# Pairwise field products on one Trainium2 core: order of the first loads, the weights' queue, and a wait ahead of the first store

## The chip, the cores and the metric

One core of one Trainium2 chip runs the program. The metric is the device time of one execution in microseconds; the kernel before takes 255.34 us, the median of three runs.

## The reference

The input is 512 rows of 40 fields of 64 numbers, and a 64 x 64 weight matrix. Each field is multiplied by the weights; then, for every pair of fields i < j (780 pairs), the projected field i is multiplied element by element with the plain field j. Everything is float32.

```python
xw = jnp.einsum('bfd,de->bfe', inputs, w)
p = xw[:, PAIR_I, :] * inputs[:, PAIR_J, :]
return p.reshape(B, -1)
```

The input is 5.24 MB, the output 102 MB.

## The kernel before

The 512 rows lie on 128 partitions, four consecutive rows on each, so a "tile" t is one of the four rows of each partition: 40 fields x 64 numbers, 10 KB a partition. All of x stays in SBUF (`x_sb`).

**Loads.** SP issues four loads of x (lines 98 to 102): the first 8 fields of the first tile ("early", 256 KB), the other 32 fields of it ("late", 1024 KB), the second tile (1280 KB), and the third and fourth together ("rest", 2560 KB). ScalarE issues two loads of the same 16 KB weights, one to each half of the partitions (line 225), before its first copy. POOL makes an identity matrix (lines 113 to 117).

**Projection.** TensorE turns two fields at a time (line 122), ScalarE copies the result from PSUM (line 196), TensorE multiplies with the weights (line 128), one half ("side") for even and one for odd fields, and ScalarE copies the projected fields to `xw_sb` (line 201). That is the path of the first 8 fields. The first projection waits for the first half of the weights, the next for the second half (line 138). The other 19 groups of 8 fields go a longer way (lines 151, 159, 167 on TensorE, 209, 213, 221 on ScalarE), in order and well ahead of their use.

**Products.** VectorE makes one product instruction for each field i of each tile (line 258): the projected field i, repeated, times fields i+1 to 39 of x. The first has 39 x 64 = 2496 numbers a partition, and each field after it 64 fewer. VectorE's first product waits for the early and the late load and for the first projected side (lines 241, 242, 249).

**Stores.** The fields of all tiles, 156 in order, are cut into 23 chunks by a list written out by hand:

```python
CHUNK_FIELDS = [1, 2, 3, 3, 4, 5, 9, 14, 4, 5, 6, 8, 15, 4, 5, 6, 8, 16, 4, 5, 6, 8, 15]
SLOTS = 4
```

Chunk c goes to buffer c % 4. When VectorE has finished a chunk, SP issues one store for it (lines 104 to 108); VectorE uses a buffer again once its store has landed (line 246). A pair is 256 bytes a row, so 32 KB for the 128 partitions: a chunk of 77 pairs is 2464 KB. SP issues all loads of x and all stores, on one queue and in order.

Each transfer of 128 partitions is cut into 128 pieces, one a partition, that are shared by the core's 16 DMA engines, 8 pieces each; the piece of the early load is 2 KB, of the late load 8 KB, of the rest 20 KB.

Of the kernel before, what the change touches and what calls it, by code (L numbers as in the profile page):

```python
# [11 lines left out]
GROUP = 8  # L12
EARLY_PART = 4
DMA_DONE = 16
LINE = 256

CHUNK_FIELDS = [1, 2, 3, 3, 4, 5, 9, 14, 4, 5, 6, 8, 15, 4, 5, 6, 8, 16, 4, 5, 6, 8, 15]
SLOTS = 4  # L20


def rec_pair_products(nc: bass.Bass, x: bass.AP, w: bass.AP, out: bass.AP):
    batch, fields, dim = x.shape
    tiles = batch // P
    groups = fields // GROUP
    row = fields * dim
# [21 lines left out]
    x_rows = x.rearrange("(p t) f d -> p (t f d)", t=tiles)  # L49
    out_rows = out.rearrange("(p t) c -> p (t c)", t=tiles)  # L50
    early = GROUP * dim

    with ExitStack() as ctx:
        def sbuf(name, shape):
# [5 lines left out]
        def sem(name):  # L60
            return ctx.enter_context(nc.semaphore(name))

        ident = sbuf("ident", [P, P])
        w_twice = sbuf("w_twice", [P, dim])
        x_sb = sbuf("x_sb", [P, tiles * row])
# [13 lines left out]
        w_landed = [sem("w_landed0"), sem("w_landed1")]  # L79
        x_first_early_landed = sem("x_first_early_landed")  # L80
        x_first_late_landed = sem("x_first_late_landed")
        x_second_landed = sem("x_second_landed")
        x_rest_landed = sem("x_rest_landed")
        first_turned = sem("first_turned")
        first_turned_copied = sem("first_turned_copied")
        first_projected = sem("first_projected")
# [9 lines left out]

        def sync_program(sp):
            sp.dma_start(x_sb[:, 0:early], x_rows[:, 0:early]).then_inc(x_first_early_landed, DMA_DONE)
            sp.dma_start(x_sb[:, early:row], x_rows[:, early:row]).then_inc(x_first_late_landed, DMA_DONE)

            sp.dma_start(x_sb[:, row:2 * row], x_rows[:, row:2 * row]).then_inc(x_second_landed, DMA_DONE)
            sp.dma_start(x_sb[:, 2 * row:tiles * row], x_rows[:, 2 * row:tiles * row]).then_inc(x_rest_landed, DMA_DONE)

            for c, pairs in enumerate(chunk_pairs):
                slot = c % SLOTS
                sp.wait_ge(chunk_ready, c + 1)
                sp.dma_start(out_rows[:, chunk_start[c] * dim:chunk_start[c + 1] * dim],
                             products[slot][:, 0:pairs * dim]).then_inc(slot_free[slot], DMA_DONE)
            for slot in range(SLOTS):
                sp.wait_ge(slot_free[slot], DMA_DONE * len(chunks[slot::SLOTS]))  # L110

# [6 lines left out]
        def tensor_program(pe):  # L118
            def turn_first_part(part):
                for k in range(EARLY_PART // PAIR):  # L120
                    at = (part * EARLY_PART + k * PAIR) * dim
                    last = nc.tensor.transpose(xT_ps[part][:, k, :], x_sb[:, at:at + P], ident[:, :])  # L122
                last.then_inc(first_turned, 1)

            def project_first_side(part, side):
                d_rows = slice(side * dim, (side + 1) * dim)
                for pair in range(EARLY_PART // PAIR):
                    last = nc.tensor.matmul(first_ps[:, side, pair * dim:(pair + 1) * dim],  # L128
                                            xT_sb[d_rows, part, pair, :], w_twice[d_rows, :], start=True, stop=True)
                last.then_inc(first_projected, 1)  # L130

            def first_group():
                turn_first_part(0)
                turn_first_part(1)

                pe.wait_ge(first_turned_copied, 1)
                for side, landed in enumerate(w_landed):
                    pe.wait_ge(landed, DMA_DONE)
                    project_first_side(0, side)
                pe.wait_ge(first_turned_copied, 2)  # L140

                for side in range(PAIR):
                    pe.wait_ge(first_ready, side + 1)
                    project_first_side(1, side)

            def turn(n):

                t, g = later_groups[n]
                for k in range(GROUP // PAIR):
                    at = t * row + (g * GROUP + k * PAIR) * dim  # L150
                    last = nc.tensor.transpose(xT_ps[n % 2][:, k, :], x_sb[:, at:at + P], ident[:, :])  # L151
                last.then_inc(turned, 1)

            def project(n):

                pe.wait_ge(turned_copied, n + 1)
                for side in range(PAIR):
                    d_rows = slice(side * dim, (side + 1) * dim)
                    last = nc.tensor.matmul(xwT_ps[n % 2][d_rows, :, :], w_twice[d_rows, :], xT_sb[d_rows, n % 2, :, :],  # L159
                                            start=True, stop=True)  # L160
                last.then_inc(projected, 1)

            def turn_back(n):

                pe.wait_ge(projected_copied, n + 1)
                for k in range(GROUP // PAIR):
                    last = nc.tensor.transpose(xw_ps[n % 2][:, k, :], xwT_sb[:, n % 2, k, :], ident[:, :])  # L167
                last.then_inc(turned_back, 1)

            def x_of_group(n):  # L170

                if n == 0:
                    pe.wait_ge(x_first_late_landed, DMA_DONE)
                elif later_groups[n] == (1, 0):
                    pe.wait_ge(x_second_landed, DMA_DONE)
                elif later_groups[n] == (2, 0):
                    pe.wait_ge(x_rest_landed, DMA_DONE)

            pe.wait_ge(ident_ready, 1)
            pe.wait_ge(x_first_early_landed, DMA_DONE)  # L180
            first_group()
            x_of_group(0)
            turn(0)
            for n in range(len(later_groups)):
                if n + 1 < len(later_groups):
                    x_of_group(n + 1)
                    turn(n + 1)
                project(n)
                if n > 0:
                    turn_back(n - 1)  # L190
            turn_back(len(later_groups) - 1)

        def scalar_program(act):
            def copy_first_turned(part):
                act.wait_ge(first_turned, part + 1)
                nc.scalar.copy(xT_sb[:, part, 0:EARLY_PART // PAIR, :],  # L196
                               xT_ps[part][:, 0:EARLY_PART // PAIR, :]).then_inc(first_turned_copied, 1)

            def copy_first_projected(part, side):
                act.wait_ge(first_projected, part * PAIR + side + 1)  # L200
                nc.scalar.copy(  # L201
                    xw_sb[:, part * EARLY_PART * dim:(part + 1) * EARLY_PART * dim].rearrange(
                        "p (pair side e) -> p side pair e", side=PAIR, e=dim)[:, side, :, :],
                    first_ps[:, side, 0:EARLY_PART // PAIR * dim].rearrange("p (pair e) -> p pair e", e=dim)
                ).then_inc(first_ready, 1)

            def copy_turned(n):
                act.wait_ge(turned, n + 1)
                nc.scalar.copy(xT_sb[:, n % 2, :, :], xT_ps[n % 2][:, :, :]).then_inc(turned_copied, 1)  # L209

            def copy_projected(n):
                act.wait_ge(projected, n + 1)
                nc.scalar.copy(xwT_sb[:, n % 2, :, :], xwT_ps[n % 2][:, :, :]).then_inc(projected_copied, 1)  # L213

            def copy_back(n):
                t, g = later_groups[n]
                act.wait_ge(turned_back, n + 1)
                if t > 0:

                    act.wait_ge(chunk_ready, group_last_chunk[(t - 1) * groups + g] + 1)  # L220
                nc.scalar.copy(xw_sb[:, g * GROUP * dim:(g + 1) * GROUP * dim].rearrange("p (k c) -> p k c", c=P),  # L221
                               xw_ps[n % 2][:, :, :]).then_inc(xw_ready, 1)

            for h, landed in enumerate(w_landed):
                act.dma_start(w_twice[h * dim:(h + 1) * dim, :], w).then_inc(landed, DMA_DONE)
            copy_first_turned(0)
            copy_first_turned(1)
            for part in range(GROUP // EARLY_PART):
                for side in range(PAIR):
                    copy_first_projected(part, side)  # L230
            copy_turned(0)
            for n in range(len(later_groups)):
                if n + 1 < len(later_groups):
                    copy_turned(n + 1)
                copy_projected(n)
                if n > 0:
                    copy_back(n - 1)
            copy_back(len(later_groups) - 1)
# [49 lines left out]
```

## Time and profile before

| | |
|---|---|
| median of three runs | 255.34 us (255.09 to 255.39) |
| the profiled execution's own time | 255.29 us |
| its span, first to last instruction | 254.0 us |
| mean rate of the DMA engines over the span | 424 GB/s |
| busy: VectorE, TensorE matmul, ScalarE | 218.8, 62.2, 33.4 us |

A span begins with the first instruction; all times in rows are microseconds from there. "SPq" and "ACTq" are instructions of SP's and ScalarE's sequencers that issue a DMA. "PE" is TensorE's matmul, "DVE" VectorE, "ACT" ScalarE. The DMA share is the mean busy share of the 16 DMA engines; a packet is counted where it begins, so short stretches can show more than 1. The time to landing of a DMA runs from its issue to the last of 16 steps of its semaphore, one from each engine.

### The profile page before, as it was taken

The numbers are of one execution on the slowest core, as the hardware profiler recorded it, in microseconds if no ns is written. First come the engines' busy times: TensorE is split into PE (matmuls) and PEld (weight loads), VectorE is DVE, ScalarE is ACT, GpSimd is POOL, SyncE is SP. The second block draws the span as 40 slices with busy tenths as digits, with TensorE's granted clock in tenths as the row PEclk, the third lists the DMA queues.
The fourth block names the chain that finished last, engine by engine and source line by source line (L and its number), as shares of the span: only waits on it lengthen the run. The fifth ranks groups of instructions, "written<-read, shape, count | busy, mean of one in ns | idle before, by whom it ended". The sixth has DMA issues, their size and how long they took to land.

```text
span 254.0 us, 791 instructions
## 1 busy us (share of the span) xinstructions
PE 62.2 (24%) x248; PEld 31.4 (12%) x248; DVE 218.8 (86%) x156; ACT 33.4 (13%) x64; POOL 0.7 (0%) x6
## 2 busy tenths in 40 slices
PE   3799500514360144161800403100000000000000
PEld 2544300202030021020400101100000000000000
DVE  0999999999999999999999999999999999940000
ACT  3266200220400202023100220101000000000000
POOL 1000000000000000000000000000000000000000
PEclk9999975665575555555775665555555555555555
DMA  7999999999999999999999999999999999999996
GB/s 268 447 334 437 432 434 449 418 445 432 451 406 455 418 447 412 464 419 424 431 459 409 441 415 452 456 417 403 473 436 410 447 417 419 463 449 411 415 441 285
DMA packets 4052, 107.56 MB, mean 424 GB/s; under 512 B 592, under 2 KB 592, under 8 KB 720
## 3 DMA queue, kind: packets, MB, share of 16 engines
q1 hardware_dynamic: 3888, 107.48, 98.8%
q10 hardware_dynamic: 160, 0.03, 0.1%
q8 instruction: 2, 0.03, 0.0%
q14 instruction: 2, 0.02, 0.0%
HBM read 5.28 MB, written 102.24 MB: 423 GB/s over the span
## 4 chain that ended last, share of the span: by engine, by line
DVE 84%; issue 2%; DMA 1%; PE 1%; ACT 0%; DVEq 0%
DVE products L258 84%; DMA x_sb<-x_dram 1%; PE first_ps L128 0%; PE xT_ps L122 0%; ACT xw_sb L201 0%; DVEq L249 0%
## 5 line engine op out<-in xcount | busy, mean ns | idle before, releaser
L258 DVE TENSOR_TENSOR products<-xw_sb,x_sb 128x2496 f32<-128x2496 f32 (+12 forms) x156 | 218.8, 1479 | 6.4 <-ACT xw_sb L201 6.4
L159 PE MATMUL xwT_ps<-xT_sb,w_twice 64*64 64x512 f32 x76 | 30.0, 879 | 88.2 <-ACT xT_sb L209 88.2
L221 ACT COPY xw_sb<-xw_ps 128x512 f32<-128x512 f32 x19 | 11.1, 590 | 127.7 <-DVE products L258 127.7
L167 PE MATMUL xw_ps<-ident,xwT_sb 128*128 128x128 f32 x76 | 17.1, 364 | 7.9 <-ACT xwT_sb L213 7.9
L159 PEld LDWEIGHTS xwT_ps<-xT_sb,w_twice 64*64 64x64 f32 x76 | 4.9, 176 | 93.4 <-ACT xT_sb L209 91.7
L151 PE MATMUL xT_ps<-ident,x_sb 128*128 128x128 f32 x76 | 15.5, 345 | 0.0
L167 PEld LDWEIGHTS xw_ps<-ident,xwT_sb 128*128 128x128 f32 x76 | 10.9, 181 | 30.6 <-issue 21.4
L151 PEld LDWEIGHTS xT_ps<-ident,x_sb 128*128 128x128 f32 x76 | 12.5, 184 | 1.7 <-issue 1.6
L213 ACT COPY xwT_sb<-xwT_ps 128x512 f32<-128x512 f32 x19 | 11.3, 596 | 4.5 <-PE xwT_ps L159 4.5
L209 ACT COPY xT_sb<-xT_ps 128x512 f32<-128x512 f32 x19 | 11.3, 594 | 1.4 <-PE xT_ps L151 1.4
L128 PE MATMUL first_ps<-w_twice,xT_sb 64*128 64x64 f32 x16 | 3.4, 429 | 1.8 <-DMA w_twice<-w_dram 1.5
L128 PEld LDWEIGHTS first_ps<-w_twice,xT_sb 64*128 64x128 f32 x16 | 2.9, 319 | 2.6 <-DMA w_twice<-w_dram 1.7
L122 PE MATMUL xT_ps<-ident,x_sb 128*128 128x128 f32 x4 | 1.1, 424 | 3.8 <-DMA x_sb<-x_dram 3.8
L196 ACT ACT_TABLE_LOAD x1 | 1.3, 1283 | 2.0 <-issue 2.0
L201 ACT COPY xw_sb<-first_ps 128x128 f32<-128x128 f32 x4 | 1.0, 268 | 4.2 <-PE first_ps L128 4.2
L122 PEld LDWEIGHTS xT_ps<-ident,x_sb 128*128 128x128 f32 x4 | 0.7, 216 | 3.7 <-issue 3.7
L196 ACT COPY xT_sb<-xT_ps 128x256 f32<-128x256 f32 x2 | 0.7, 372 | 1.3 <-PE xT_ps L122 1.2
L115 POOL TENSOR_SCALAR_AFFINE_SELECT ident<-ident 128x128 f32<-128x128 f32 x1 | 0.3, 294 | 0.2 <-POOL ident L113 0.2
L113 POOL MEMSET ident<- 128x128 f32 x1 | 0.2, 206 | 0.3 <-POOLq L282 0.3
L282 POOL MEMSET const-bfloat16-1.0<- 128x1 bf16 x1 | 0.1, 103 | 0.0
L282 POOL MEMSET const-uint8-127<- 128x1 uint8 x1 | 0.1, 103 | 0.0
L282 POOL MEMSET const-float32-0.0<- 128x1 f32 x1 | 0.1, 99 | 0.2 <-issue 0.2
(1 smaller groups left out, 0.1 us busy)
## 6 DMA issues: line engine op xcount, KB each, us to landing
out_dram<-products SPq DMA_DIRECT2D x3, 5088.0 KB, 24.6
out_dram<-products SPq DMA_DIRECT2D x2, 5120.0 KB, 24.6
out_dram<-products SPq DMA_DIRECT2D x2, 4992.0 KB, 26.4
out_dram<-products SPq DMA_DIRECT2D x2, 4960.0 KB, 17.3
out_dram<-products SPq DMA_DIRECT2D x2, 4896.0 KB, 17.6
out_dram<-products SPq DMA_DIRECT2D x2, 4672.0 KB, 23.5
out_dram<-products SPq DMA_DIRECT2D x2, 3840.0 KB, 21.9
out_dram<-products SPq DMA_DIRECT2D x1, 4736.0 KB, 20.2
```

The costliest lines, as they stand in the source:

```text
L122: last = nc.tensor.transpose(xT_ps[part][:, k, :], x_sb[:, at:at + P], ident[:, :])
L128: last = nc.tensor.matmul(first_ps[:, side, pair * dim:(pair + 1) * dim], xT_sb[d_rows, part, pair, :], w_twice[d_rows, :], start=True, st ...
L151: last = nc.tensor.transpose(xT_ps[n % 2][:, k, :], x_sb[:, at:at + P], ident[:, :])
L159: last = nc.tensor.matmul(xwT_ps[n % 2][d_rows, :, :], w_twice[d_rows, :], xT_sb[d_rows, n % 2, :, :], start=True, stop=True)
L167: last = nc.tensor.transpose(xw_ps[n % 2][:, k, :], xwT_sb[:, n % 2, k, :], ident[:, :])
L196: nc.scalar.copy(xT_sb[:, part, 0:EARLY_PART // PAIR, :], xT_ps[part][:, 0:EARLY_PART // PAIR, :]).then_inc(first_turned_copied, 1)
L201: nc.scalar.copy(xw_sb[:, part * EARLY_PART * dim:(part + 1) * EARLY_PART * dim].rearrange("p (pair side e) -> p side pair e", side=PAIR, ...
L209: nc.scalar.copy(xT_sb[:, n % 2, :, :], xT_ps[n % 2][:, :, :]).then_inc(turned_copied, 1)
L213: nc.scalar.copy(xwT_sb[:, n % 2, :, :], xwT_ps[n % 2][:, :, :]).then_inc(projected_copied, 1)
L221: nc.scalar.copy(xw_sb[:, g * GROUP * dim:(g + 1) * GROUP * dim].rearrange("p (k c) -> p k c", c=P), xw_ps[n % 2][:, :, :]).then_inc(xw_re ...
L258: last = nc.vector.tensor_tensor(products[slot][:, at:at + later * dim].rearrange("p (j e) -> p j e", e=dim), xw_sb[:, i * dim:(i + 1) * d ...
L282: nc = bacc.Bacc("TRN2", target_bir_lowering=False, num_devices=1, dynamic_dma_scratch_size=1024)
```

## The change

Three things change in the order of the first transfers. ScalarE, and no longer SP, issues the late load, as its first instruction. The weights' two loads move from ScalarE to SP, behind the early load. The rest is cut in two: all but the last 20 fields ("most", 1920 KB), then the last 20 fields ("last", 640 KB); SP waits until "most" has landed before it turns to the stores, and TensorE waits for both parts ahead of the third tile. The list of chunks begins 2, 2, 3, 3, 3 in place of 1, 2, 3, 3, 4; from field 13 on it is the same.

```diff
+LAST_FIELDS = 20
-CHUNK_FIELDS = [1, 2, 3, 3, 4, 5, 9, 14, 4, 5, 6, 8, 15, 4, 5, 6, 8, 16, 4, 5, 6, 8, 15]
+CHUNK_FIELDS = [2, 2, 3, 3, 3, 5, 9, 14, 4, 5, 6, 8, 15, 4, 5, 6, 8, 16, 4, 5, 6, 8, 15]
...
+    most = tiles * row - LAST_FIELDS * dim
...
         def sync_program(sp):
             sp.dma_start(x_sb[:, 0:early], x_rows[:, 0:early]).then_inc(x_first_early_landed, DMA_DONE)
-            sp.dma_start(x_sb[:, early:row], x_rows[:, early:row]).then_inc(x_first_late_landed, DMA_DONE)
-
+            for h, landed in enumerate(w_landed):
+                sp.dma_start(w_twice[h * dim:(h + 1) * dim, :], w).then_inc(landed, DMA_DONE)
             sp.dma_start(x_sb[:, row:2 * row], x_rows[:, row:2 * row]).then_inc(x_second_landed, DMA_DONE)
-            sp.dma_start(x_sb[:, 2 * row:tiles * row], x_rows[:, 2 * row:tiles * row]).then_inc(x_rest_landed, DMA_DONE)
-
+            sp.dma_start(x_sb[:, 2 * row:most], x_rows[:, 2 * row:most]).then_inc(x_most_landed, DMA_DONE)
+            sp.dma_start(x_sb[:, most:tiles * row], x_rows[:, most:tiles * row]).then_inc(x_last_landed, DMA_DONE)
+
+
+            sp.wait_ge(x_most_landed, DMA_DONE)
             for c, pairs in enumerate(chunk_pairs):
...
                 elif later_groups[n] == (2, 0):
-                    pe.wait_ge(x_rest_landed, DMA_DONE)
+                    pe.wait_ge(x_most_landed, DMA_DONE)
+                    pe.wait_ge(x_last_landed, DMA_DONE)
...
-            for h, landed in enumerate(w_landed):
-                act.dma_start(w_twice[h * dim:(h + 1) * dim, :], w).then_inc(landed, DMA_DONE)
+
+            act.dma_start(x_sb[:, early:row], x_rows[:, early:row]).then_inc(x_first_late_landed, DMA_DONE)
             copy_first_turned(0)
```

## Rows read from the trace of the kernel before

**Rows 1.** The page: DMA in 40 equal slices of the span, and the queues.

```profile
DMA  7999999999999999999999999999999999999996
GB/s 268 447 334 437 432 434 449 418 445 432 451 406 455 418 447 412 464 419 424 431 459 409 441 415 452 456 417 403 473 436 410 447 417 419 463 449 411 415 441 285
...
q1 hardware_dynamic: 3888, 107.48, 98.8%
```

**Rows 2.** The page's groups: VectorE's products.

```profile
L258 DVE TENSOR_TENSOR products<-xw_sb,x_sb 128x2496 f32<-128x2496 f32 (+12 forms) x156 | 218.8, 1479 | 6.4 <-ACT xw_sb L201 6.4
```

**Rows 3.** The timeline: issues of DMAs and TensorE's first projection (start, us, what).

```profile
0.73 1.19 ACTq L225 DMA_DIRECT2D w_twice<-w_dram  x2
0.74 0.38 SPq L98 DMA_DIRECT2D x_sb<-x_dram  x1
1.17 0.43 SPq L99 DMA_DIRECT2D x_sb<-x_dram  x1
1.65 0.42 SPq L101 DMA_DIRECT2D x_sb<-x_dram  x1
2.12 0.56 SPq L102 DMA_DIRECT2D x_sb<-x_dram  x1
...
4.89 1.11 PE L128 MATMUL first_ps<-w_twice,xT_sb 64*128 64x64 f32 x4
...
9.23 0.35 SPq L107 DMA_DIRECT2D out_dram<-products  x1
...
44.40 0.33 SPq L107 DMA_DIRECT2D out_dram<-products  x1
...
55.22 0.33 SPq L107 DMA_DIRECT2D out_dram<-products  x1
...
225.28 0.33 SPq L107 DMA_DIRECT2D out_dram<-products  x1
```

**Rows 4.** DMA issues by stretch (KB, us to landing): loads, 44.40's store, the last.

```profile
x_sb<-x_dram SPq DMA_DIRECT2D x1, 256.0 KB, 2.9
w_twice<-w_dram ACTq DMA_DIRECT2D x1, 16.0 KB, 3.1
...
x_sb<-x_dram SPq DMA_DIRECT2D x1, 1024.0 KB, 5.1
...
w_twice<-w_dram ACTq DMA_DIRECT2D x1, 16.0 KB, 6.2
x_sb<-x_dram SPq DMA_DIRECT2D x1, 1280.0 KB, 7.7
...
x_sb<-x_dram SPq DMA_DIRECT2D x1, 2560.0 KB, 14.6
...
out_dram<-products SPq DMA_DIRECT2D x1, 3840.0 KB, 15.2
...
out_dram<-products SPq DMA_DIRECT2D x1, 3840.0 KB, 28.6
```

**Rows 5.** Windows by stage: engines' busy time, and last the DMA share and GB/s.

```profile
core 0: us, PE busy (x) PEld busy (x) DVE busy (x) ACT busy (x) POOL busy (x), PEclk, DMA share, GB/s
...
1.70:5.70 4.00, 1.89 (x8) 1.52 (x8) 0.00 (x0) 2.03 (x3) 0.00 (x0) 1.00 1.02 362
5.70:12.40 6.70, 4.91 (x24) 3.91 (x25) 5.95 (x3) 1.91 (x6) 0.00 (x0) 1.00 1.02 434
12.40:16.40 4.00, 4.00 (x18) 1.53 (x15) 4.00 (x2) 1.90 (x4) 0.00 (x0) 1.00 0.97 283
16.40:24.40 8.00, 8.00 (x50) 4.09 (x49) 8.00 (x5) 6.49 (x13) 0.00 (x0) 1.00 1.02 438
...
1.74:2.83 1.09, 0.00 (x0) 0.00 (x0) 0.00 (x0) 0.88 (x1) 0.00 (x0) 1.00 0.93 232
```

**Rows 6.** DMA packets begun from 57.2 to 57.5 (40 slices), and from 57.4 to 57.9.

```profile
GB/s 0 0 0 0 0 0 0 0 0 0 0 0 0 0 0 0 0 0 0 0 0 0 0 0 0 0 0 0 0 0 0 1 5222 0 0 0 0 0 0 1
...
DMA packets 22, 0.43 MB, mean 862 GB/s; under 512 B 11, under 2 KB 11, under 8 KB 11
```

**Rows 7.** DMA packets begun from 1.7 to 1.8, in 40 slices.

```profile
GB/s 0 0 0 0 0 0 0 0 0 0 0 0 0 0 0 0 819 0 0 0 819 0 0 0 819 0 0 0 0 0 0 0 0 0 0 0 0 0 0 819
```

**Rows 8.** The weights' tile: ScalarE's two issues (duration in ns min/median/max).

```profile
L225 ACTq DMA_DIRECT2D w_twice<-w_dram x2: 544/578/613, 0.7 to 1.3; - x2
```

**Rows 9.** The timeline of VectorE: the first product; fields 5 and 6.

```profile
6.45 2.76 DVE L258 TENSOR_TENSOR products<-xw_sb,x_sb 128x2496 f32<-128x2496 f32 x1 [6.45 <-ACT xw_sb L201]
...
19.13 4.69 DVE L258 TENSOR_TENSOR products<-xw_sb,x_sb 128x2176 f32<-128x2176 f32 x2
```

More of the change, by code:

```diff
@@ L82, in rec_pair_products @@
         x_second_landed = sem("x_second_landed")
-        x_rest_landed = sem("x_rest_landed")
+        x_most_landed = sem("x_most_landed")
+        x_last_landed = sem("x_last_landed")
         first_turned = sem("first_turned")
```

## The prediction, made before the change was run

> **What bounds the kernel now.** I read the slices of the page and its queue table first. The DMA engines are busy from the second slice to the last, and the queue that carries the loads of x and all stores takes 98.8% of 16 engines' span [rows 1]. The bytes are the same before and after, so only places where the engines move less than their steady rate can be won or lost. VectorE is busy 218.8 us [rows 2] but is done long before the end: the last store is issued at 225.28 [rows 3] and lands 28.6 us later [rows 4]. At the end, stores wait for engines and not for products.
>
> The windows by stage then show where the rate falls short [rows 5]. From 5.70 to 12.40 the engines move 434 GB/s, from 16.40 to 24.40 438. Between, from 12.40 to 16.40, they move 283 although their busy share is 0.97: 4.0 x (1 - 283/434) = 1.39 us are lost while the last load runs out with the first store queued behind it since 9.23 [rows 3]. From 1.70 to 5.70 they move 362, a loss of 4.0 x (1 - 362/434) = 0.66 us. These two are all that a new order of the loads can win.
>
> The last view is the time to landing of each load [rows 4], counted from its issue [rows 3]. The early columns land at 0.74 + 2.9 = 3.64, the first half of the weights at 0.73 + 3.1 = 3.83, the late columns at 1.17 + 5.1 = 6.27, the second half of the weights at 1.31 + 6.2 = 7.5, the second tile at 1.65 + 7.7 = 9.35, the rest at 2.12 + 14.6 = 16.72. The second half of the weights, 16 KB, was issued before 2 us and yet landed after the whole 1024 KB of the late columns: a queue's DMA had to let the other queue's DMA through first.
>
> **What VectorE must deliver.** An engine that stores may run dry when products come late, so the stores' lead matters. The tightest store that both kernels share is the seventh (fields 18 to 26): issued at 55.22 [rows 3]. Its first packet moves at 57.44, 11 of 16 engines have begun by 57.9 (22 packets, 11 of them the 4 bytes of a semaphore) [rows 6], and the one behind most begins near 59, since the store ahead of it lands there at 44.40 + 15.2 = 59.6 [rows 3, 4]. The shortest way from an issue to a first packet that a row shows is the first load's, 0.74 to 1.74, 1.0 us [rows 3, 7]. So this store could be issued 57.44 - 55.22 - 1.0 = 1.2 us later without any engine waiting, 1.6 us at a typical engine (57.8), and about 2.8 us at the last one.
>
> **The change part by part.**
>
> *Late columns on ScalarE's queue.* Issued at 0.73 in place of 1.17, next to the early columns. It may fill part of the 0.66 us lost at the start: at least nothing, at most 0.66. I take 0.2, since the loss lies mostly in the first 1.1 us, where the windows show 232 GB/s [rows 5] and the early columns' 2 KB pieces fill the engines, which stay as they are.
>
> *Weights on SP's queue, behind the early columns.* SP issues two small DMAs more before the second tile (0.54 to 0.61 us each on ScalarE [rows 8]); the second tile's issue moves from 1.65 to about 2.4, covered by the late columns, which keep the engines busy to about 6. The price is elsewhere. With the order that the landings show [rows 4], each engine serves early columns (SP), then the late columns (ScalarE), and only then the weights (SP). Both halves of the weights then land about 0.2 after the late columns, as 3.83 stands to 3.64: 6.27 - 0.2 + 0.2 = 6.3 in place of 3.83. TensorE's first projection, started at 4.89 by the copy of its operand, waits for that; from its start to VectorE's first product are 6.45 - 4.89 = 1.56 us [rows 3, 9]. VectorE starts at 7.86, 1.4 us later. Bounds: 0 later (weights served ahead of the late columns) and 2.6 later (rival B).
>
> The Trainium skill ("DMA: Bandwidth & Descriptors", Queues, rings and completion order) says that an engine goes round its queues and drains a packet of some 9 to 17 descriptors before it switches. The trace agrees: the second half of the weights waited for the whole late load [rows 4].
>
> *Last 20 fields apart, first store gated.* Without the loss the rest would land 2560 KB / 434 GB/s = 6.04 us after the second tile, at 15.39 (16.72 now; by this measure 1.33 are lost, by the windows 1.39). Three quarters of it are the new "most", landing at 9.35 + 4.53 = 13.88, and 0.2 earlier with the first part: 13.7. SP has no other work there; chunk 0 (fields 0 and 1) is ready 5.3 us after VectorE's start, at 13.1, so the load is the later gate. The issue follows within 0.1 us (9.23 after a product that ended at 6.45 + 2.76 = 9.21 [rows 3, 9]), and its packets come 1.0 us on, at 14.7 to 14.8. The last 640 KB move for 1.51 us and land at 15.2. So the store reaches the engines some 0.4 us before the loads are through, where it now lies in front of them for 6 us. I read the dip as the store's reads taking the way that the loads' last pieces need, because nothing else is new in that window; then at most 0.4 of 1.39 stays and some 1.1 is won. Bounds: 0 (the dip belongs to the end of any load) to 1.39, or a loss of 0.3 if the way takes 1.7 instead of 1.0. One load more costs its pieces; the windows show 434 and 438 GB/s for pieces of different size [rows 5], so below 0.02 us: nothing.
>
> *Chunks [2,2,3,3,3,...].* Same bytes and same number of stores. The first store is 77 pairs (2464 KB), the second 73. They keep the engines to 15.2 + 4800 KB / 434 GB/s = 26.5. The third (fields 4 to 6) is ready when field 6 ends, 19.13 + 4.69 = 23.82 now [rows 9], 25.2 after, at the engines 1.0 later at 26.2: just in time. This part covers the gate; it wins nothing itself.
>
> **Sum.** The engines' stream gets 0.2 + 1.1 = 1.3 us ahead, VectorE falls 1.4 behind. At the seventh store the packets can start at 55.22 + 1.4 + 1.0 = 57.6. An engine that began at 57.8 wins 0.2 there, the one that began near 59 wins all 1.3. The run ends with the engine that is last, so its gain lies between; I take 0.7, near the middle, as I can't see which engines of that window end last. After it the lead grows: of the 28.6 us that the last store takes to land [rows 4], its own transfer is 3840 KB / 434 GB/s = 9.1 and the rest is mostly waiting for stores ahead of it. So the profiled execution's 255.29 (span 254.0 and 1.3 around it, 0.05 under the median 255.34) goes to 254.6.
>
> **Rivals.**
>
> *B, slower: the early columns share their turn.* Both queues issue at 0.73 and 0.74, nearly a tie. If on any engine the late columns' 8 KB pieces go first or between, the early columns land with them, at up to 6.2 in place of 3.64, and TensorE, then VectorE, start 2.6 later, at 9.0. Against it: in the profile before, ScalarE's first DMA, issued at 0.73, landed after the early ones [rows 4]. For it: that one was 16 KB and tells little of a full load. Price at the seventh store: 55.22 + 2.6 + 1.0 = 58.8, against 57.44 to 59 now: from 0.2 won to 1.4 lost, 1.0 at the typical engine. I take 0.5 lost: 255.8. It decides once VectorE starts more than some 2.1 us late.
>
> The same page (SWDGE vs HWDGE vs iDMA) gives a packet, where an engine switches, as preferably at most 4096 B; by that, 2 KB and 8 KB pieces alternate and B would hold. The landing of the second weights after all late pieces speaks against it [rows 4].
>
> *C, the dip stays.* If the fall to 283 GB/s belongs to the end of the loads and not to the store behind them, the gate does nothing that it is meant to do. Left is 0.2 from the start, and the seventh store allows that at nearly all engines: 255.1. For it: no row shows a load that ends without a store behind it.
>
> *D, the weights are served first.* If ScalarE's descriptors come later than the weights' on SP, the weights land near 3.9, VectorE starts when it did, and the whole 1.3 counts: 254.0. For it: ScalarE's issue of 64 rows took 0.54 us [rows 8], SP's of 128 rows 0.38 [rows 3].
>
> **How the numbers follow.** Chances: forecast 0.47, B 0.26, C 0.17, D 0.10. What a measurement here can tell from no change is 0.2%, 0.5 us, so faster means under 254.83 and slower over 255.85. The forecast's own range is 254.0 to 255.1 (0.2 to 1.3 won) and gives 0.37 to faster, 0.10 to same. D gives 0.10 to faster. B gives 0.02 faster, 0.12 same, 0.12 slower. C gives 0.01, 0.15, 0.01. Together 0.50, 0.37, 0.13. The range takes in D below and B's middle above: 253.9 to 255.9.
>
> **What the profile after would show.** The weights landing near 6.3 and VectorE's first product at 7.9 (D: 6.5, B: 9.0); the first store issued at 13.7 to 14.0; 12.4 to 16.4 at over 380 GB/s (C: under 310); the seventh store issued near 56.6 with its first packet 1.0 us later. I am wrong in the gate if that window stays at 283, wrong in the lead if the seventh store's packets still come 2 us after its issue, and wrong in sign if VectorE starts at 9 and the engines move nothing for some tenths before that store.

## The result and the profile after

The changed kernel takes 256.15 us (median of 8 runs, 255.85 to 256.56) against 255.30 of the kernel before (8 runs): ratio 1.0029, 95% interval 1.0018 to 1.0041. It is slower, by more than the 0.2% of the prediction's bound and outside its range, which ended at 255.9. The profiled execution took 256.56, at the upper end of its runs; its span is 255.3.

The timeline of the first 9 us of the changed kernel (start, us, what) answers to [rows 3, 9]:

```profile
0.73 0.40 ACTq L233 DMA_DIRECT2D x_sb<-x_dram  x1
...
0.73 0.38 SPq L102 DMA_DIRECT2D x_sb<-x_dram  x1
...
1.17 1.16 SPq L104 DMA_DIRECT2D w_twice<-w_dram  x2
2.37 0.64 SPq L105 DMA_DIRECT2D x_sb<-x_dram  x1
...
6.31 1.09 PE L129 MATMUL xT_ps<-ident,x_sb 128*128 128x128 f32 x4 [6.31 <-DMA x_sb<-x_dram]
...
7.43 1.12 PE L135 MATMUL first_ps<-w_twice,xT_sb 64*128 64x64 f32 x8
...
8.98 2.76 DVE L266 TENSOR_TENSOR products<-xw_sb,x_sb 128x2496 f32<-128x2496 f32 x1 [8.98 <-ACT xw_sb L209]
```

The second last column of a DMA issue's row is its size in KB, the last the time to landing; the loads of the changed kernel, to be held against [rows 4]:

```profile
x_sb<-x_dram ACTq DMA_DIRECT2D x1, 1024.0 KB, 5.7
x_sb<-x_dram SPq DMA_DIRECT2D x1, 256.0 KB, 5.4
...
x_sb<-x_dram SPq DMA_DIRECT2D x1, 1920.0 KB, 11.8
...
x_sb<-x_dram SPq DMA_DIRECT2D x1, 640.0 KB, 12.8
```

The early columns land at 0.73 + 5.4 = 6.13 in place of 3.64, 0.3 before the late columns (0.73 + 5.7 = 6.43) that were issued beside them. TensorE's first step waits for them, and VectorE begins at 8.98 in place of 6.45, 2.53 later. The weights, by then landed, hold nothing up: TensorE's projection follows the copies of its operand without a gap.

Why the small load came so late shows in the packets by queue (packets, MB, share of 16 engines) from 3.4 to 5.2 us. First the changed kernel; q10 is ScalarE's queue, q1 SP's:

```profile
DMA packets 145, 0.74 MB, mean 408 GB/s; under 512 B 2, under 2 KB 2, under 8 KB 73
...
q10 hardware_dynamic: 72, 0.59, 78.1%
q1 hardware_dynamic: 73, 0.15, 23.0%
```

For each packet of 8 KB one of 2 KB moved, 72 to 73: the two loads took turns. Only 2 of these packets are steps of a semaphore (under 512 B), so by 5.2 almost no engine was through with the early columns. Then the kernel before in the same stretch, where the second half of the weights lay on ScalarE's queue, issued by 1.9:

```profile
DMA packets 90, 0.74 MB, mean 410 GB/s; under 512 B 0, under 2 KB 0, under 8 KB 0
...
q1 hardware_dynamic: 90, 0.74, 98.6%
```

No packet of q10 there at all.

The windows by stage of the changed kernel answer to [rows 5] (the last two columns are the DMA share and GB/s):

```profile
1.70:5.70 4.00, 0.00 (x0) 0.00 (x0) 0.00 (x0) 0.74 (x1) 0.00 (x0) 1.00 0.94 336
5.70:12.40 6.70, 5.62 (x30) 4.54 (x32) 3.42 (x2) 2.49 (x8) 0.00 (x0) 1.00 1.03 422
12.40:16.40 4.00, 4.00 (x14) 1.19 (x11) 4.00 (x2) 1.53 (x4) 0.00 (x0) 1.00 0.84 354
16.40:24.40 8.00, 8.00 (x49) 4.08 (x49) 8.00 (x5) 6.54 (x12) 0.00 (x0) 1.00 1.05 451
```

From 12.40 to 16.40 the rate rose from 283 to 354 GB/s, with a DMA share of 0.84 in place of 0.97: the engines are no longer held up, they wait a little for the first store. So the part of the change that was meant for that stretch works. At the start the rate fell, from 362 to 336.

The third store was late too. Its issue, and the window before its first packet, which begins at 27.22, 0.84 after the issue:

```profile
26.38 0.33 SPq L114 DMA_DIRECT2D out_dram<-products  x1
```

```profile
26.30:27.20 0.90, 0.90 (x10) 0.84 (x8) 0.90 (x2) 0.00 (x0) 0.00 (x0) 1.00 0.80 330
```

What the change was paid with shows most plainly at the seventh store. Its issue, the window before its first packet, and the 40 slices from 58.5 to 58.8 in which its packets begin, to be held against [rows 3, 6]:

```profile
57.75 0.33 SPq L114 DMA_DIRECT2D out_dram<-products  x1
```

```profile
57.80:58.57 0.77, 0.00 (x0) 0.00 (x0) 0.77 (x2) 0.76 (x2) 0.00 (x0) 0.50 0.09 40
```

```profile
GB/s 0 0 0 0 0 0 0 0 0 0 0 5222 15667 5222 5222 5222 0 0 5222 5222 5222 5222 5222 0 5222 0 0 5222 0 0 5222 0 0 0 0 0 0 0 0 0
DMA packets 15, 0.59 MB, mean 1958 GB/s; under 512 B 0, under 2 KB 0, under 8 KB 0
```

For 0.77 us only 40 GB/s begin to move, and then 15 of 16 engines start within 0.15 us, the first 0.84 after the issue. They stood waiting for the products. Before, the first packet moved at 57.44, 2.2 after the issue and spread over 0.6 us, each engine taking the store when it was through with the one ahead. The store's first packet is 58.59 - 57.44 = 1.15 us later; the kernel is 0.85 slower.

### The profile page after: what moved, and what is told of

The parts are those of the page before. It is cut to its first block, busy times and chain, and to the rows that moved or that the text cites. A ratio compares the mean times of both kernels' runs of the same rounds, so it can differ in the third digit from the quotient of the medians.

```text
span 255.3 us, 794 instructions
## 1 busy us (share of the span) xinstructions
PE 63.0 (25%) x248; PEld 31.2 (12%) x248; DVE 218.8 (86%) x156; ACT 33.3 (13%) x64; POOL 0.7 (0%) x6
## 3 DMA queue, kind: packets, MB, share of 16 engines
q10 hardware_dynamic: 144, 1.05, 1.1%
## 4 chain that ended last, share of the span: by engine, by line
DVE 84%; issue 2%; DMA 2%; PE 1%; ACT 0%; DVEq 0%
DVE products L266 84%; DMA x_sb<-x_dram 2%; PE first_ps L135 0%; PE xT_ps L129 0%; ACT xw_sb L209 0%; DVEq L257 0%
## 5 line engine op out<-in xcount | busy, mean ns | idle before, releaser
L166 PE MATMUL xwT_ps<-xT_sb,w_twice 64*64 64x512 f32 x76 | 31.4, 918 | 88.7 <-ACT xT_sb L217 88.7
L135 PE MATMUL first_ps<-w_twice,xT_sb 64*128 64x64 f32 x16 | 2.3, 428 | 0.5 <-ACT xw_sb L209 0.4
L135 PEld LDWEIGHTS first_ps<-w_twice,xT_sb 64*128 64x128 f32 x16 | 2.0, 318 | 1.0 <-issue 0.6
```

## The experiments

Theory 1 is that the early columns' late landing made VectorE late and the stores ran dry at the third and the seventh; theory 2 that the wait ahead of the first store is the loss. Ratios are to the kernel before, run on the same chip, with the 95% interval.

**The new queues without the gate, the split and the chunks.** The late load on ScalarE and the weights on SP, everything else as before:

```diff
             sp.dma_start(x_sb[:, 0:early], x_rows[:, 0:early]).then_inc(x_first_early_landed, DMA_DONE)
-            sp.dma_start(x_sb[:, early:row], x_rows[:, early:row]).then_inc(x_first_late_landed, DMA_DONE)
+            for h, landed in enumerate(w_landed):
+                sp.dma_start(w_twice[h * dim:(h + 1) * dim, :], w).then_inc(landed, DMA_DONE)
...
-            for h, landed in enumerate(w_landed):
-                act.dma_start(w_twice[h * dim:(h + 1) * dim, :], w).then_inc(landed, DMA_DONE)
+            act.dma_start(x_sb[:, early:row], x_rows[:, early:row]).then_inc(x_first_late_landed, DMA_DONE)
```

> The kernel before with the late load on ScalarE and the weights on SP, nothing else. Theory 1: early columns land at about 6.2, VectorE begins at about 9.0, the seventh store goes out near 57.7 and its first packet follows 0.8 to 0.9 later; 255.9 to 256.4, all of the loss in this one part. Theory 2: the time before, 255.0 to 255.5.

256.28 us, 1.0035 (1.0023 to 1.0047). VectorE's first product and the seventh store's issue in this run:

```profile
8.89 2.76 DVE L258 TENSOR_TENSOR products<-xw_sb,x_sb 128x2496 f32<-128x2496 f32 x1 [8.89 <-ACT xw_sb L202]
...
57.66 0.33 SPq L108 DMA_DIRECT2D out_dram<-products  x1
```

All of the loss is in this one part; the intervals of the two kernels overlap.

**The gate, the split and the chunks without the new queues.** The changed kernel with that part undone: the late load on SP, the weights on ScalarE.

```diff
-            for h, landed in enumerate(w_landed):
-                sp.dma_start(w_twice[h * dim:(h + 1) * dim, :], w).then_inc(landed, DMA_DONE)
+            sp.dma_start(x_sb[:, early:row], x_rows[:, early:row]).then_inc(x_first_late_landed, DMA_DONE)
...
-            act.dma_start(x_sb[:, early:row], x_rows[:, early:row]).then_inc(x_first_late_landed, DMA_DONE)
+            for h, landed in enumerate(w_landed):
+                act.dma_start(w_twice[h * dim:(h + 1) * dim, :], w).then_inc(landed, DMA_DONE)
```

> Late load back on SP and weights back on ScalarE; the rest cut in two, the wait ahead of the first store and the new chunk list stay. Theory 1 (the change lost its time because the early columns shared the engines with the late ones, so that VectorE began at 8.98 in place of 6.45 and the stores ran dry at the third and the seventh): early columns land at about 3.6, VectorE begins at about 6.45, the rate from 12.4 to 16.4 stays over 350 GB/s, the seventh store goes out at 55.2 and its first packet waits over 1 us for the stores ahead of it; 254.0 to 254.8 us. Theory 2 (the wait ahead of the first store is the loss: it sends that store out at 14.8 in place of 9.2 and the engines idle): at or over 255.8.

254.56 us, 0.9969 (0.9958 to 0.9981): clearly faster than before. The window of the dip:

```profile
12.40:16.40 4.00, 4.00 (x22) 1.67 (x20) 4.00 (x2) 2.56 (x6) 0.00 (x0) 1.00 0.93 391
```

The gate, the split and the chunks together win about 0.7 us; the new queues take it away. That the changed kernel with the gate (1.0029) hardly differs from the queues alone (1.0035) says the same from the other side: once VectorE sets the pace, an earlier stream of stores is worth nothing.

**The same without the wait.** One line of the kernel above goes:

```diff
-            sp.wait_ge(x_most_landed, DMA_DONE)
```

> The same as gate_alone without SP's wait ahead of the first store. Theory 1, with the dip laid to the store queued behind the loads: from 12.4 to 16.4 the rate is back near 283 GB/s and the time near the kernel before, 255.0 to 255.5, some 1 us over gate_alone. If the dip belongs to the end of any load: as low a rate in gate_alone, and equal times. Theory 2: faster than gate_alone by 0.5 or more.

254.73 us, 0.9977 (0.9967 to 0.9987), within the interval of the run above. The dip did not come back to 283:

```profile
12.40:16.40 4.00, 4.00 (x18) 1.58 (x15) 4.00 (x2) 1.84 (x4) 0.00 (x0) 1.00 1.03 376
```

The expectation missed. The first store is not issued at 9.23 here but at 11.87, because its chunk is larger. So the wait itself is worth little beside the larger first chunk: 0.17 us between the two medians.

**The chunks alone.** The kernel before with the new list:

```diff
-CHUNK_FIELDS = [1, 2, 3, 3, 4, 5, 9, 14, 4, 5, 6, 8, 15, 4, 5, 6, 8, 16, 4, 5, 6, 8, 15]
+CHUNK_FIELDS = [2, 2, 3, 3, 3, 5, 9, 14, 4, 5, 6, 8, 15, 4, 5, 6, 8, 16, 4, 5, 6, 8, 15]
```

> The kernel before with the new list of chunks, nothing else. Theory 1: no difference, 255.0 to 255.5, since the first two stores still lie behind the loads when they are issued. A rival: the larger first chunk holds the first store back (issued near 11.8 in place of 9.2) and with it the dip or the lead; then a change of 0.5 or more.

254.88 us, 0.9988 (0.9973 to 1.0002): unclear, but the window reads

```profile
12.40:16.40 4.00, 4.00 (x17) 1.41 (x14) 4.00 (x3) 1.81 (x4) 0.00 (x0) 1.00 1.04 433
```

With the first store issued at 12.61 there is no dip at all. The rival had it right: the list acts as a gate. In this execution one engine was late with the late load and VectorE began at 7.22, so the seventh store was waited for (0.84 from issue to first packet); how much of the gain that costs is not shown.

**Only the issue time of the first store.** The kernel before, chunks and loads untouched, with one wait on an event of ScalarE near 12.5:

```diff
+            sp.wait_ge(turned_copied, 2)
             for c, pairs in enumerate(chunk_pairs):
```

> The kernel before with one wait more: SP holds the first store until ScalarE's second copy of a turned group, near 12.6 in place of 9.2. Loads, queues and chunks are those of before. If the dip from 12.4 to 16.4 comes from a store that is queued long before the loads end: over 380 GB/s there in place of 283, and 254.6 to 254.9. If chunks_alone won by its larger chunks: 283 and 255.1 to 255.5.

254.60 us, 0.9965 (0.9942 to 0.9988); 402 GB/s in the window. It was run once more:

> hold_store once more, with more rounds, beside the two below: 254.3 to 254.8, the first store's first packet before 15, the dip gone.

254.15 us, 0.9951 (0.9935 to 0.9967). The first store's issue and the window:

```profile
12.40 0.35 SPq L108 DMA_DIRECT2D out_dram<-products  x1
```

```profile
12.40:16.40 4.00, 4.00 (x16) 1.41 (x13) 4.00 (x2) 1.46 (x3) 0.00 (x0) 1.00 1.03 418
```

This is the cleanest test of the dip: a store of the same 1248 KB, issued 3.2 us later, still behind the loads, and the engines move 418 in place of 283 GB/s. The dip belongs to a store that is queued long before the loads end, and neither to the end of the loads nor to the size of a chunk. With one line, this is the fastest kind of kernel seen here.

**VectorE alone made late.** The kernel before, with VectorE's first product waiting for the second tile too:

```diff
             dve.wait_ge(x_first_late_landed, DMA_DONE)
+            dve.wait_ge(x_second_landed, DMA_DONE)
```

> The kernel before with one wait more on VectorE: its first product also waits for the second tile, which lands at 9.4. Loads, queues, weights, chunks and the first store's wait are those of before. Theory 1 (VectorE's start sets the end through the seventh store): VectorE begins near 9.5, the seventh store goes out near 58.2 and its first packet 0.84 later at 59.0, 0.4 to 0.5 after queues_alone; 256.3 to 256.9. If the new order of loads and queues cost time by itself and not through VectorE: 255.2 to 255.6.

257.13 us, 1.0076 (1.0049 to 1.0103), 0.2 over the expected range. VectorE began at 9.53; the seventh store's issue, and the slices from 59.0 to 59.3 in which its packets begin:

```profile
58.30 0.33 SPq L107 DMA_DIRECT2D out_dram<-products  x1
```

```profile
GB/s 0 0 0 0 0 0 0 0 0 0 0 0 0 0 0 0 0 0 5222 15667 5222 5222 5222 0 0 5222 10445 0 5222 5222 5222 0 0 0 5222 0 0 5222 0 0
```

First packet at 59.14, 0.84 after the issue, as in the changed kernel. No load or queue was changed, so a late VectorE is enough to make the loss. That the new order costs nothing beside that is not shown exactly; the table below leaves little room for it (1.01 us for a shift of 1.05 in the queues alone, 1.81 for 1.70 here).

**The late load 0.6 us after the early one.** The changed kernel with one half of the weights ahead of the late load on ScalarE's queue:

```diff
-            for h, landed in enumerate(w_landed):
-                sp.dma_start(w_twice[h * dim:(h + 1) * dim, :], w).then_inc(landed, DMA_DONE)
+            sp.dma_start(w_twice[1 * dim:2 * dim, :], w).then_inc(w_landed[1], DMA_DONE)
...
+            act.dma_start(w_twice[0 * dim:1 * dim, :], w).then_inc(w_landed[0], DMA_DONE)
             act.dma_start(x_sb[:, early:row], x_rows[:, early:row]).then_inc(x_first_late_landed, DMA_DONE)
```

> The changed kernel with one half of the weights ahead of the late load on ScalarE's queue, so that the late load is issued near 1.3 in place of 0.73; the other half stays behind the early load on SP. Theory 1a (two queues' pieces alternate only when both loads reach the engines together; 0.6 us apart, the first goes through whole): early columns land near 3.7, VectorE begins near 6.5 to 7.0, 254.3 to 254.9. Theory 1b (two queues always alternate): early columns land after 5, VectorE begins after 7.8, 255.4 or more.

258.46 us, 1.0111 (1.0075 to 1.0146): both theories missed, and the miss taught most. The loads (KB, us to landing), the packets by queue from 3.4 to 5.4 and from 6.4 to 10.9, and VectorE's first product:

```profile
x_sb<-x_dram SPq DMA_DIRECT2D x1, 1280.0 KB, 9.5
...
x_sb<-x_dram ACTq DMA_DIRECT2D x1, 1024.0 KB, 9.6
x_sb<-x_dram SPq DMA_DIRECT2D x1, 256.0 KB, 2.6
...
q10 hardware_dynamic: 82, 0.67, 86.5%
q1 hardware_dynamic: 10, 0.02, 3.2%
...
q1 hardware_dynamic: 166, 1.81, 96.4%
q10 hardware_dynamic: 21, 0.14, 7.4%
...
10.97 2.76 DVE L266 TENSOR_TENSOR products<-xw_sb,x_sb 128x2496 f32<-128x2496 f32 x1 [10.97 <-DMA x_sb<-x_dram]
```

The early columns were not held up and landed at 0.73 + 2.6 = 3.3, as theory 1a said. The late load, issued at 1.32, met the second tile on the other queue (issued at 1.74). Most of it still went ahead of that tile: from 3.4 to 5.4 its queue moved 82 packets, SP's 10. But after 6.4, among 166 packets of SP's queue, ScalarE's still had 21. By their 0.14 MB they are 17 pieces of 8 KB and four steps of the semaphore, one from each engine: twelve engines were through, and four mixed the rest of the load with the second tile. A load has landed only when its last engine is through. This one landed at 1.32 + 9.6 = 10.9, and VectorE, which waits for it, began at 10.97.

**Everything on SP.** The changed kernel with the late load on SP behind the weights:

```diff
             for h, landed in enumerate(w_landed):
                 sp.dma_start(w_twice[h * dim:(h + 1) * dim, :], w).then_inc(landed, DMA_DONE)
+            sp.dma_start(x_sb[:, early:row], x_rows[:, early:row]).then_inc(x_first_late_landed, DMA_DONE)
...
-            act.dma_start(x_sb[:, early:row], x_rows[:, early:row]).then_inc(x_first_late_landed, DMA_DONE)
```

> The changed kernel with the late load on SP behind the weights: early, weights, late, second tile, most, last on one queue. If the loss comes from the late load's sharing with the early one and not from the weights' place: early columns land near 3.7, both halves of the weights before 4.5, VectorE begins at 6.4 to 6.8, 254.3 to 254.9. If the weights on SP cost by themselves (two more issues ahead of the large loads): over 255.2.

255.73 us, 1.0004 (0.9984 to 1.0023): over 255.2, as expected if the weights on SP cost something by themselves. The issues and the first window:

```profile
1.16 1.17 SPq L104 DMA_DIRECT2D w_twice<-w_dram  x2
2.37 0.58 SPq L105 DMA_DIRECT2D x_sb<-x_dram  x1
```

```profile
1.70:5.70 4.00, 2.21 (x12) 1.65 (x12) 0.00 (x0) 1.06 (x3) 0.00 (x0) 1.00 0.78 227
```

Sharing is gone, but the weights' two issues hold the late load back to 2.37, the engines run dry (227 GB/s in place of 362), VectorE begins at 7.55, and the whole gain of the gate goes. So the weights on SP do have a price, in front of a load; in the changed kernel the late load on the other queue covers most of it (336 GB/s).

**The seventh store cut in two.** The changed kernel with a shorter seventh chunk:

```diff
-CHUNK_FIELDS = [2, 2, 3, 3, 3, 5, 9, 14, 4, 5, 6, 8, 15, 4, 5, 6, 8, 16, 4, 5, 6, 8, 15]
+CHUNK_FIELDS = [2, 2, 3, 3, 3, 5, 5, 4, 14, 4, 5, 6, 8, 15, 4, 5, 6, 8, 16, 4, 5, 6, 8, 15]
```

> The changed kernel with its seventh store (9 fields) cut into one of 5 and one of 4 fields; VectorE still begins at 9.0. Theory 1 (the late start costs its time where the seventh store's packets are not there when the engines are): no engine waits near 57.5 any more, the stream from there on is up to 1.1 us earlier on most engines and 0 to 0.7 on the last, 255.3 to 255.9. If the lost time lies in the first 20 us and not at the seventh store: 256.0 to 256.3, as the changed kernel.

255.76 us, 1.0009 (0.9995 to 1.0024), against 1.0029 for the changed kernel. By the medians 0.33 us of the 0.85 are left, with VectorE as late as ever (8.90), and the wait moved on to the next store: the one of 14 fields is issued at 68.97 and its first packet follows at 69.81, 0.84 later. The intervals overlap, so by times alone this stays weak; the packets show the wait's move.

The same cut was made in the two kernels that are faster than before.

> hold_store with its seventh store cut into one of 5 and one of 4 fields. In hold_store that store's first packet followed its issue by 0.83 us, the least seen, so engines waited for VectorE there. If that wait is what is left: 0.2 to 0.6 under hold_again, 253.9 to 254.4, and the eighth store's packets still wait for the ones ahead. If the engine that runs behind the others sets the end, as it waited for nothing there: equal to hold_again within 0.2.

> gate_alone with its seventh store cut the same way. There the store's first packet came 1.26 us after its issue, more than the least of 0.83 to 0.85, so no engine waited: equal to gate_alone, 254.4 to 254.8.

254.21 us, 0.9965 (0.9948 to 0.9983), beside hold_again's 254.15; and 254.53, 0.9967 (0.9950 to 0.9984), beside gate_alone's 0.9969. Neither gains. In hold_again the seventh store had 1.17 us from issue to first packet, more than the least, so that the wait seen in hold_store, where VectorE began at 6.63 and not 6.40, was not there to be removed.

**The runs in a row.** The seventh store's first packet (57.44 before) and the median against that of the kernel before:

| kernel | VectorE begins | seventh store's first packet | later by | slower by |
|---|---|---|---|---|
| queues alone | 8.89 | 58.49 | 1.05 | 1.01 |
| changed kernel | 8.98 | 58.59 | 1.15 | 0.85 |
| VectorE late | 9.53 | 59.14 | 1.70 | 1.81 |
| late load second | 10.97 | 60.58 | 3.14 | 3.03 |

The slices in which this store's packets begin, for queues alone (58.3 to 58.6), the late load second (60.5 to 60.8) and hold_again (56.3 to 56.6):

```profile
GB/s 0 0 0 0 0 0 0 0 0 0 0 0 0 0 0 0 0 0 0 0 0 0 0 0 0 5222 0 20890 5222 0 5222 0 5222 0 10445 0 5222 5222 5222 0
...
GB/s 0 0 0 0 0 0 0 0 0 0 5222 5222 15667 5222 5222 0 0 0 15667 0 0 5222 5222 0 0 5222 5222 0 0 0 5222 0 0 0 0 0 0 0 0 0
...
GB/s 0 0 0 0 1 5222 0 0 0 0 0 0 0 0 0 0 0 0 1 5223 5222 1 5222 0 0 1 5223 5222 0 1 5222 0 0 0 0 0 0 0 0 0
```

Where VectorE is late, the end moves with the earliest engines at this store, nearly one for one. The profiled executions say it more sharply, and for the faster kernels too: from the seventh store's first packet to the execution's time there are 197.8 to 198.2 us in all eleven kernels here that have this store whole (57.44 and 255.29 before, 58.59 and 256.56 in the changed kernel, 60.58 and 258.62 with the late load second, 56.34 and 254.36 in hold_again).

## Why the prediction was wrong

**What bounds the kernel: right.** Bytes and rate fix all but the two stretches named, and the stores' lead at the seventh store was the limit.

**The dip: right in kind.** It was read as the first store's reads being in the way of the loads' last pieces. Holding that store back removes it (hold_again), so rival C, a dip that stays, is out. That it is the reads that are in the way is still only an argument: no run shows what the engines do inside. The size was put at 1.1; gate_alone gave 0.7, the hold 1.2 (255.31 to 254.15). The gate gives less: "most" was to land at 13.7 and the store to follow within 0.1, but in gate_alone the store was issued at 14.14 and its first packet came at 14.99, with a DMA share of 0.93 in the window, so that some engines waited for it; in the changed kernel "most" landed only at 3.05 + 11.8 = 14.9.

**The start: wrong in sign, small.** Taken as 0.2 won; the window went from 362 to 336 GB/s, 4.0 x 26 / 434 = 0.24 lost.

**The weights' order: the step that failed.** "With the order that the landings show, each engine serves early columns (SP), then the late columns (ScalarE), and only then the weights (SP)." From one row, the weights that waited for the late load, I took a rule of whole turns. Two loads issued at 0.73 on two queues took turns packet by packet, and the early columns, not the weights, became what VectorE waits for: it began at 8.98, not at 7.86. That was rival B, with its numbers: landing "at up to 6.2" (6.13), VectorE "at 9.0" (8.98). It had a chance of 0.26 and ought to have had more: the prediction itself noted that the row spoke of 16 KB "and tells little of a full load". The term for the late columns had the same step in it, since it took the early columns' pieces as ones "which stay as they are".

The Trainium skill ("DMA: Bandwidth & Descriptors", Queues, rings and completion order) has an engine drain a packet of some 9 to 17 descriptors before it switches; 72 to 73 packets of two queues in one stretch do not agree with that for pieces of 2 and 8 KB. What the Trainium skill says on the same page (SWDGE vs HWDGE vs iDMA: a packet, at which an engine switches, of preferably at most 4096 B) fits that they take turns, but not the size of a turn: two pieces of 2 KB would make such a packet, and the counts show one.

**The price at the seventh store: too low, in B and in the forecast.** For B the prediction worked out 1.4 us lost at the first engines and 1.0 at the typical engine, and then took 0.5, towards the engine furthest behind, since "The run ends with the engine that is last". The runs above show the end following the first engines. The one furthest behind kept only part of its lag: in the changed kernel the sixteenth engine began this store at 59.28, 0.7 after the first. Why the end follows the first engines so closely is not shown. With 1.0 in place of 0.5, B would have stood at 256.3, with 1.4 at 256.7, and the range would have had to reach it; the result was 256.15, and 256.56 in the profiled execution.

The forecast leans on the same step. It had the first packets at 57.6, later than the 57.44 of before, and yet took 0.7 us won. By this the forecast's 254.6 would have been missed even with the weights alone late. An estimate from chunks_alone, where the seventh store was waited for too: there VectorE began at 7.22, and the profiled execution took 254.99; VectorE at 7.86 would be 0.64 later, at about 255.6.

**The way from issue to first packet** was taken as 1.0, from the first load. Whenever an engine waited for a store it was 0.83 to 0.85; that made the lead 0.15 larger than reckoned and cost the prediction nothing.

## What to carry to other kernels

A small load that gates the first work should not share its moment with a large one on another queue: here the two took turns, and the small one landed with the large one. A load that is late on a few engines is late for whoever waits for it. In a kernel that a stream of stores bounds, look for the store with the least time between its issue and its first packet, and count every delay of the producer against that lead at the engines that are free first. And a first store queued long before the loads end can be held back to just ahead of their end, with one wait.

## What the runs showed that was not expected

**The dip depends on how early the first store is queued.** From 12.40 to 16.40 the engines moved 283 GB/s with the store issued at 9.23, 323 at 11.68 (queues alone), 388 at 12.32 (VectorE late), 403 at 12.37 (hold_finer), 418 at 12.40 (hold_again), 433 at 12.61 (chunks_alone) and 402 at 12.84 (hold_store). From about 12.3 on, the rate no longer follows the time of the issue. In all of these the last load was the same 2560 KB on SP, and the store stood behind it on the same queue; the first chunk and the queues of the earliest loads differ between some of them, but not between the kernel before and the three that hold the store.

**Why the weights waited and the columns took turns stays open.** In the kernel before, 16 KB on ScalarE's queue, issued at 1.31, moved nothing from 3.4 to 5.2 while SP's late load went through. In the changed kernel, two loads issued at the same moment took turns. With the late load second, issued 0.4 us before the second tile, twelve engines let it through first and four mixed the two. A reading that fits all three is that an engine takes pieces in ahead of moving them, so that what matters is which pieces had arrived when it took them; no run here tests it.

**From issue to first packet of a store, 0.83 to 0.85 us,** in every run in which the engines stood waiting for it.
